# Another static order of instructions for all five engines, and other PSUM banks, in a two-layer state-space and expert kernel

**Profiler page.** One profiled execution on the slowest core, in us unless ns is written; L12 is line 12 of the kernel. 1 busy time (PEld: TensorE's weight loads), 2 busy tenths in 40 slices (PEclk: granted clock), 3 DMA queues, 4 the chain that ended last, 5 costly groups with the idle time before them and its releaser, 6 DMA issues.

```text
span 244.7 us, 4590 instructions; the slowest of 8 cores (242.8 to 244.7 us)
## 1 busy us (share of the span) xinstructions
PE 214.1 (87%) x1170; PEld 176.9 (72%) x1170; DVE 175.7 (72%) x355; ACT 184.0 (75%) x443; POOL 127.3 (52%) x175
## 2 busy tenths in 40 slices
...
GB/s 149 244 164 73 230 170 9 35 137 86 7 87 171 68 103 1 164 180 0 171 84 7 86 4 0 3 3 0 0 3 0 0 3 0 1 0 3 1 0 86
DMA packets 6057, 15.49 MB, mean 63 GB/s; under 512 B 848, under 2 KB 2704, under 8 KB 6032
## 3 DMA queue, kind: packets, MB, share of 16 engines
q1 hardware_dynamic: 5600, 14.90, 21.3%
...
## 4 chain that ended last, share of the span: by engine, by line
PE 53%; DVE 18%; ACT 13%; issue 11%; DMA 2%; POOL 1%; DVEq 1%; ACTq 1%; POOLq 0%
PE bank L523 40%; DVE state L1118 8%; PE bank L627 5%; DVE prod L1126 5%; ACT bank L842 5%; ACT xn L732 2%; PE bank L535 2%; DMA V<-in_vecs 2%; PE bank L622 2%; ACT L728 1%; PE bank L660 1%; PE bank L584 1%; DVE xr L1132 1%; PE bank L694 1%; ACT g L877 1%
## 5 line engine op out<-in xcount | busy, mean ns | idle before, releaser
L966 POOL TENSOR_TENSOR state<-du,b_sb 128x512 f32<-128x512 f32 x64 | 81.1, 1280 | 16.2 <-DVE prod L1126 8.2
L1118 DVE TENSOR_TENSOR_SCAN state<-bank,carry,state 128x256 f32<-128x256 f32 x96 | 66.8, 735 | 0.9 <-ACT bank L842 0.7
L842 ACT ACTIVATE bank<-delta,neg_a 128x256 f32<-128x256 f32 x128 | 55.0, 469 | 5.1 <-DVE state L1118 4.6
L1126 DVE TENSOR_TENSOR prod<-state,bank 128x512 f32<-128x512 f32 x64 | 43.0, 672 | 4.8 <-PE bank L622 3.6
L976 POOL TENSOR_TENSOR root<-ssq,minus_half 128x2 f32<-128x2 f32 x20 | 14.5, 724 | 59.6 <-ACT xn L732 59.4
L728 ACT ACT_TABLE_LOAD x29 | 37.2, 1283 | 2.6 <-issue 2.1
L627 PE MATMUL bank<-C,prod 128*128 128x128 f32 x256 | 38.1, 288 | 0.2
L627 PEld LDWEIGHTS bank<-C,prod 128*128 128x128 f32 x256 | 32.3, 150 | 2.6 <-DVE prod L1126 0.9
L523 PE MATMUL bank<-g,H 128*128 128x256 f32 x128 | 29.9, 380 | 0.0
L523 PE MATMUL bank<-h,H 128*128 128x256 f32 x128 | 29.8, 381 | 0.0
L622 PE MATMUL bank<-bc,sel_c 128*128 128x256 bf16 x64 | 18.0, 281 | 10.4 <-DVE prod L1126 10.1
(11 more groups left out here) (140 smaller groups left out, 321.4 us busy)
## 6 DMA issues: line engine op xcount, KB each, us to landing
...
```

The source lines that it names most:

```text
L842: nc.scalar.activation(da_of(k, d), delta[:, d, t0:t0 + T], ACT.Exp, scale=neg_a[:, d * NS + n:d * NS + n + 1]).then_inc(mine(step), 1)
L966: last = nc.gpsimd.tensor_tensor(state[:, k % RING, :, 0:T], du[:, :, t0:t0 + T], b_sb[:, g % SLOTS, None, i * T:(i + 1) * T].to_broadcast ...
L1118: last = nc.vector.tensor_tensor_scan(tile, da_of(k, d), tile, carry[:, n, d:d + 1] if c else 0.0, ALU.mult, ALU.add)
L1126: last = nc.vector.tensor_tensor(prod[:, k % PRODS, :, 0:T], state[:, k % RING, :, 0:T], c_of(k)[:, None, :].to_broadcast([P, ND, T]), ALU ...
```

**Starting point.**

| | before |
|---|---|
| median of 3 runs | 262.23 us (248.72 to 262.82) |
| profiled execution | 246.59 us, span 244.7 us on the slowest core |
| TensorE matmul busy | 214.1 us (87%) |
| VectorE busy | 175.7 us (72%) |
| ScalarE busy | 184.0 us (75%), of it 29 table loads 37.2 us |
| GpSimd busy | 127.3 us (52%) |
| DMA | 15.49 MB, 21.3% of 16 engines on the main queue |

**Computes.**

```python
h = _layernorm(x) * (1 + ca) + sa
x = x + ga * L0_attn(h)      # Mamba block: in-projection, causal conv of 4 taps, silu, delta = softplus,
                             # scan over 256 channels x 16 states, gate silu(z), out-projection, layer norm
h = _layernorm(x) * (1 + cb) + sb
x = x + gb * L0_ffn(h)       # silu(w1 h) * (w2 h), then h1, gelu, h2, gelu, w3; 512 hidden
h = _layernorm(x) * (1 + ca) + sa
x = x + ga * L1_attn(h)      # gated linear recurrence in blocks of 16 positions
h = _layernorm(x) * (1 + cb) + sb
x = x + gb * L1_ffn(h)       # 8 experts of rank 64, the top 2 of each token
```

**Modification.** All five lists are permuted, and most steps of TensorE that are not of a tick get another bank. Each list holds the same steps as before; no operation, shape or buffer in SBUF is changed. `D` is the list of DMA on the queue of SyncE: `x` input chunks, `w` pieces of weights (0, 1: `w12`; 2, 3: `h1`; 4, 5: `h2`; 6, 7: `w3`), `wm` the second part of the modulation weights, `bout` and `b` the rows of B out to HBM and back. The core of the diff:

```diff
--- before.py
+++ after.py
@@ -83,85 +83,85 @@
 ORDERS = {
     "P": """
-icen.0@5 wcf.0@6 itr.0@5 modp@7 wcf.1@6 conv.0.0@5 conv.0.1@6 dtf.0@7 bc.0@6 icen.1@7 dtf.1@5 z.0.0@6 dt.0.1@5
-itr.1@7 dt.0.0@6 conv.1.0@7 conv.1.1 c.0 z.1.0@6 c.1 c.2 dt.1.0@6 dt.1.1 y0.0 c.3 ys.2 ys.1 ys.0 c.4 bc.1@6 c.5
...
-cen.1.2@5 ys.58 ys.60 c.61 ys.59 h1.2.0@7 c.62 h1.2.1 c.63 ys.62 ys.61 ys.63 tr.1.2@6 cen.0.4@3 turn.3@4
-h1.2.2@6 cen.3.0@4 h1.2.3 tr.0.4@3 cen.1.3@7 tr.3.0@4 lg.0@3 cen.3.1@4 h2.2.0@6 h2.2.2@3 tr.3.1@4 h2.2.3
-gate.3.0@4 gate.3.2@7 up.3.0@0 gate.3.1 gate.3.3 up.3.2@2 up.3.1 up.3.3 tr.1.3@4 h2.2.1 gts.1@2 h1.3.2@4
-h1.3.0@6 h1.3.3 h1.3.1 down.2@4 h2.3.0@6 cen.2.2@4 h2.3.2@2 h2.3.1 tr.2.2@4 h2.3.3 cen.2.3@4 ao.1@6 down.3@2
-cen.1.4@6 cen.3.2@2 tr.2.3@4 e1.0.0@3 tr.1.4@6 tr.3.2@2 lg.1@6 cen.3.3@2 gts.2@4 e1.1.0@6 tr.3.3@2 gts.3@2
-sw.0@6 ao.2@4 e1.0.1@2 cen.2.4@4 e1.1.1@0 ao.3@3 tr.2.4@4 sw.1@7 cen.3.4@3 lg.2@4 e1.2.0@0 e1.2.1@6 tr.3.4@3
-cb.0@0 lg.3@3 e1.3.0@6 e1.3.1@7 sw.2@3 cb.1@6 sw.3@7 cb.2@3 cb.3@7
+icen.0@5 wcf.1@6 itr.0@5 modp@7 wcf.0@6 dtf.1@7 conv.0.1@5 conv.0.0@6 dtf.0@5 bc.0@6 icen.1@5 z.0.0@7 dt.0.1@6
+dt.0.0@7 itr.1@5 z.1.0@5 conv.1.0@6 conv.1.1 c.0 c.1 bc.1@5 c.2 dt.1.0@6 dt.1.1 c.3 c.4 y0.0 ys.2 ys.0 c.5 ys.1
...
+up.2.1 ys.60 ys.58 c.62 ys.61 h1.2.0@7 tr.0.4@1 c.63 ys.62 h1.2.1 ys.63 h1.2.2@3 turn.3@6 e1.0.1@4 cen.3.0@6
+h1.2.3 cen.1.2@7 lg.0@0 tr.3.0@6 h2.2.2@3 cen.3.1@6 h2.2.3 h2.2.0@0 tr.3.1@3 h2.2.1 gate.3.2@3 gate.3.0@6
+up.3.0@1 gate.3.1 up.3.2@0 gate.3.3 up.3.1 up.3.3 down.2@6 tr.1.2@0 h1.3.0@7 h1.3.2@0 h1.3.1 h1.3.3 cen.1.3@7
+cen.2.2@6 h2.3.0@0 h2.3.2@1 h2.3.1 tr.1.3@4 h2.3.3 tr.2.2@0 gts.1@4 down.3@1 cen.2.3@4 cen.3.2@1 sw.0@0 e1.0.0@7
+tr.3.2@1 tr.2.3@7 cen.3.3@1 gts.2@7 ao.1@4 tr.3.3@1 cen.1.4@4 gts.3@1 cb.0@7 ao.2@4 tr.1.4@1 cen.2.4@4 e1.1.1@1
+lg.1@0 ao.3@6 tr.2.4@4 cen.3.4@6 lg.2@4 e1.1.0@0 e1.2.1@3 tr.3.4@6 sw.1@4 lg.3@6 e1.2.0@0 e1.3.1@2 e1.3.0@6
+sw.2@1 sw.3@5 cb.1@4 cb.3@0 cb.2@1
 """,
     "A": """
-cond isq.0 imod.0 wconv.1 nega u.0.0 u.0.1 bcf.0 bch.0 isq.1 inrm.1 zs.0.0 bcm.0 sexp.0 sln.0 imod.1 da.2.1
-da.1.0 da.1.1 da.0.1 da.2.0 da.0.0 u.1 zs.1.0 skip.0.0 da.3.0 da.3.1 da.4.1 da.4.0 da.5.0 da.5.1 da.6.1 skip.0.1
...
-zs.2.0 da.17.0 da.18.1 da.16.1 da.18.0 da.17.1 inrm.3 da.16.0 u.2 da.19.1 bcf.2 da.20.1 da.20.0 da.19.0 ra.2
...
-nrm.1.2 m2.1 sq.0.4 ygc.3 g1.2.0 sq.3.0 nrm.0.4 m4.0 g1.2.1 sq.1.3 sq.3.1 nrm.1.3 m1.3 si.3.0 tt.0 si.3.1 xp.1
-g2.2.1 g2.2.0 g1.3.1 g1.3.0 th.1 ash.1 al.1 sq.2.2 nrm.2.2 g2.3.0 m2.2 g2.3.1 sq.2.3 nrm.2.3 sq.1.4 sq.3.2
-nrm.1.4 xp.2 m4.1 m2.3 sq.3.3 th.2 al.2 ash.2 xp.3 eg.1.0 th.3 sq.2.4 eg.0.0 tt.1 nrm.2.4 eg.0.1 m4.2 eg.1.1
-sq.3.4 eg.2.0 tt.2 eg.2.1 m4.3 tt.3 eg.3.0 eg.3.1
+nega isq.0 cond wconv.1 imod.0 u.0.1 u.0.0 bcf.0 bch.0 isq.1 zs.0.0 inrm.1 sexp.0 imod.1 sln.0 bcm.0 da.0.1
+da.1.0 da.0.0 da.2.0 skip.0.0 da.1.1 da.2.1 u.1 zs.1.0 da.3.1 da.3.0 da.4.1 da.4.0 bcf.1 da.5.1 da.5.0 da.6.1
...
+da.16.0 da.15.1 skip.1.1 inrm.3 u.2 zs.2.0 da.17.1 da.17.0 da.18.0 da.18.1 bcf.2 bch.2 imod.3 da.19.1 ra.2
...
+m4.0 ygc.3 g1.2.0 sq.3.0 g1.2.1 sq.3.1 g2.2.1 sq.1.2 m1.3 g2.2.0 si.3.0 si.3.1 nrm.1.2 m2.1 g1.3.0 g1.3.1 sq.1.3
+sq.2.2 nrm.2.2 nrm.1.3 eg.0.1 xp.1 g2.3.0 g2.3.1 m2.2 th.1 ash.1 al.1 tt.0 sq.2.3 sq.3.2 nrm.2.3 eg.0.0 m2.3
+xp.2 sq.3.3 th.2 al.2 ash.2 xp.3 sq.1.4 th.3 nrm.1.4 m4.1 sq.2.4 nrm.2.4 m4.2 tt.1 sq.3.4 tt.2 eg.1.0 m4.3 tt.3
+eg.1.1 eg.3.0 eg.3.1 eg.2.1 eg.2.0
 """,
     "V": """
...
-sc.60.1 prod.60 gd.2.1 gd.2.0 sc.62.0 prod.61 sc.62.1 sc.63.0 prod.62 sc.63.1 prod.63 x3.0 gy.3 nrm.3.0 x1.3
-top1.0 nrm.3.1 gd.3.0 gd.3.1 top2.0 b2.1 x2.2 asc.1 msk.1 qsc.1 hm.1 x3.1 x2.3 nrm.3.2 wt.0 top1.1 top2.1
-nrm.3.3 b2.2 asc.2 msk.2 qsc.2 hm.2 al.3 b2.3 ash.3 x3.2 asc.3 msk.3 qsc.3 hm.3 wt.1 we.0.0 x3.3 we.0.1 we.1.0
-top1.2 nrm.3.4 we.1.1 top2.2 wt.2 top1.3 top2.3 we.2.0 wt.3 we.2.1 we.3.0 we.3.1 x4.1 x4.2 x4.0 x4.3
...
+sc.59.0 prod.55 sc.57.1 prod.56 hm.0 sc.58.0 prod.57 sc.58.1 x3.0 sc.59.1 prod.58 sc.60.0 prod.59 sc.60.1
+sc.61.0 prod.60 sc.61.1 gd.2.1 prod.61 gd.2.0 sc.62.0 sc.62.1 prod.62 sc.63.0 sc.63.1 prod.63 gy.3 x2.1 nrm.3.0
+top1.0 x1.3 nrm.3.1 top2.0 gd.3.0 gd.3.1 x2.2 x2.3 b2.1 wt.0 nrm.3.2 asc.1 msk.1 we.0.0 qsc.1 hm.1 we.0.1
+nrm.3.3 b2.2 x3.1 asc.2 msk.2 qsc.2 hm.2 b2.3 ash.3 al.3 asc.3 x3.2 msk.3 qsc.3 hm.3 top1.1 x3.3 top2.1 wt.1
+top1.2 nrm.3.4 top2.2 we.1.0 top1.3 top2.3 wt.2 wt.3 we.1.1 we.3.0 x4.0 we.3.1 we.2.0 we.2.1 x4.1 x4.3 x4.2
 """,
...
     "D": """
-x.2 wm x.3 x.1 w.4 w.1 bout.0 b.0 w.0 b.1 b.2 b.3 w.2 bout.1 b.5 b.4 b.6 bout.2 w.3 b.8 b.7 b.9 w.7 b.11 b.10
-w.6 bout.3 w.5 b.13 b.12 b.14 b.15 st.1 st.2 st.0 st.3
+x.1 x.3 w.3 w.6 wm bout.0 b.0 w.7 w.0 b.1 w.2 w.1 b.2 x.2 b.3 bout.1 b.4 b.5 b.6 b.7 w.5 w.4 bout.2 b.8 bout.3
+b.9 b.11 b.10 b.13 b.12 b.15 b.14 st.1 st.3 st.0 st.2
 """
```

More of the change, by code:

```diff
@@ L85 @@
     "P": """
-icen.0@5 wcf.0@6 itr.0@5 modp@7 wcf.1@6 conv.0.0@5 conv.0.1@6 dtf.0@7 bc.0@6 icen.1@7 dtf.1@5 z.0.0@6 dt.0.1@5
-itr.1@7 dt.0.0@6 conv.1.0@7 conv.1.1 c.0 z.1.0@6 c.1 c.2 dt.1.0@6 dt.1.1 y0.0 c.3 ys.2 ys.1 ys.0 c.4 bc.1@6 c.5
-ys.3 c.6 c.7 ys.4 icen.2@6 c.8 outf@7 c.9 ys.7 icen.3@5 ys.5 c.10 ys.6 itr.2@6 mod2@7 c.11 z.2.0@6 ys.8 c.12
-ys.9 ys.11 c.13 ys.10 conv.2.0@6 ys.13 c.14 conv.2.1 c.15 ys.12 ys.14 ys.15 bc.2@6 c.16 dt.2.0@7 c.17 dt.2.1
-c.18 turn.0@6 cen.0.0@6 y0.1 c.19 ys.18 c.20 ys.19 ys.16 ys.17 itr.3@7 c.21 tr.0.0@6 conv.3.0@7 c.22 cen.0.1@6
@@ L106 @@
-cb.0@0 lg.3@3 e1.3.0@6 e1.3.1@7 sw.2@3 cb.1@6 sw.3@7 cb.2@3 cb.3@7
+icen.0@5 wcf.1@6 itr.0@5 modp@7 wcf.0@6 dtf.1@7 conv.0.1@5 conv.0.0@6 dtf.0@5 bc.0@6 icen.1@5 z.0.0@7 dt.0.1@6
+dt.0.0@7 itr.1@5 z.1.0@5 conv.1.0@6 conv.1.1 c.0 c.1 bc.1@5 c.2 dt.1.0@6 dt.1.1 c.3 c.4 y0.0 ys.2 ys.0 c.5 ys.1
+c.6 ys.3 ys.4 ys.5 c.7 icen.2@6 c.8 outf@5 c.9 ys.6 icen.3@7 ys.8 itr.2@6 c.10 ys.9 mod2@5 c.11 conv.2.0@6 c.12
+ys.7 conv.2.1 c.13 ys.12 z.2.0@5 bc.2@6 ys.10 ys.13 itr.3@5 c.14 dt.2.0@7 c.15 ys.14 dt.2.1 ys.11 c.16 ys.15
@@ new lines @@
+z.3.0@5 c.17 turn.0@7 y0.1 ys.16 c.18 cen.0.0@7 c.19 conv.3.0@6 conv.3.1 c.20 tr.0.0@5 ys.19 c.21 ys.18 ys.20
+ys.17 c.22 cen.0.1@5 c.23 dt.3.0@6 c.24 dt.3.1 ys.22 c.25 bc.3@7 ys.23 ys.21 ys.24 tr.0.1@5 c.26 c.27 gate.0.2@5
+gate.0.3 c.28 gate.0.0@6 up.0.2@7 gate.0.1 ys.25 c.29 ys.27 up.0.0@6 up.0.3 ys.26 c.30 up.0.1 ys.28 ys.29 ys.30
+c.31 h1.0.2@7 ys.31 h1.0.3 c.32 turn.1@6 y0.2 h1.0.0@5 c.33 h1.0.1 c.34 ys.33 cen.1.0@6 ys.32 c.35 h2.0.0@7 c.36
+h2.0.2@5 c.37 h2.0.1 c.38 h2.0.3 ys.34 c.39 tr.1.0@7 ys.35 c.40 down.0@5 cen.1.1@7 ys.36 ys.38 cen.0.2@5 c.41
@@ new lines @@
+ys.37 ys.40 ys.39 c.42 tr.1.1@7 ys.41 c.43 gate.1.0@7 up.1.2@5 tr.0.2@6 c.44 gate.1.1 ys.42 gate.1.2@6 c.45
+gate.1.3 up.1.3 ys.43 c.46 cen.0.3@6 ys.45 up.1.0@7 c.47 up.1.1 ys.46 ys.44 ys.47 tr.0.3@7 c.48 h1.1.2@6
+turn.2@7 gts.0@5 c.49 y0.3 h1.1.3 cen.2.0@7 c.50 h1.1.0@5 ys.49 c.51 h1.1.1 c.52 ys.51 ys.48 ys.50 tr.2.0@7 c.53
+h2.1.2@5 c.54 cen.2.1@7 h2.1.0@6 ys.53 h2.1.3 tr.2.1@7 c.55 h2.1.1 c.56 ys.52 gate.2.2@7 ys.54 c.57 ys.55 ao.0@5
+gate.2.3 ys.57 c.58 gate.2.0@5 ys.56 gate.2.1 c.59 down.1@6 c.60 up.2.2@5 ys.59 up.2.3 up.2.0@7 c.61 cen.0.4@1
@@ L107 @@
+lg.1@0 ao.3@6 tr.2.4@4 cen.3.4@6 lg.2@4 e1.1.0@0 e1.2.1@3 tr.3.4@6 sw.1@4 lg.3@6 e1.2.0@0 e1.3.1@2 e1.3.0@6
+sw.2@1 sw.3@5 cb.1@4 cb.3@0 cb.2@1
 """,
     "A": """
-cond isq.0 imod.0 wconv.1 nega u.0.0 u.0.1 bcf.0 bch.0 isq.1 inrm.1 zs.0.0 bcm.0 sexp.0 sln.0 imod.1 da.2.1
-da.1.0 da.1.1 da.0.1 da.2.0 da.0.0 u.1 zs.1.0 skip.0.0 da.3.0 da.3.1 da.4.1 da.4.0 da.5.0 da.5.1 da.6.1 skip.0.1
-da.6.0 ra.1 da.7.1 da.8.1 da.8.0 da.7.0 da.9.1 da.9.0 sexp.1 sln.1 bcf.1 da.10.0 bch.1 da.10.1 skip.1.1 da.12.1
@@ L112 @@
-da.11.0 da.12.0 isq.2 da.11.1 da.13.1 bcm.1 inrm.2 da.13.0 da.15.0 imod.2 isq.3 da.14.0 skip.1.0 da.14.1 da.15.1
-zs.2.0 da.17.0 da.18.1 da.16.1 da.18.0 da.17.1 inrm.3 da.16.0 u.2 da.19.1 bcf.2 da.20.1 da.20.0 da.19.0 ra.2
-ygc.0 bch.2 da.21.1 da.22.0 sexp.2 da.22.1 sq.0.0 da.21.0 da.23.1 da.23.0 nrm.0.0 sln.2 imod.3 da.24.0 da.24.1
-da.25.1 da.25.0 da.26.0 sq.0.1 bcm.2 da.26.1 da.27.0 da.28.0 da.27.1 nrm.0.1 m1.0 da.28.1 da.29.0 da.29.1
-da.30.1 da.30.0 si.0.0 skip.2.0 zs.3.0 u.3 da.31.0 da.31.1 da.32.0 da.32.1 da.33.1 da.33.0 si.0.1 bcf.3 da.34.1
@@ L117 @@
[L117 to L121, removed]
@@ L122 @@
-da.55.0 da.55.1 th.0 da.56.1 sq.2.0 al.0 da.57.0 da.57.1 nrm.2.0 da.58.0 ash.0 da.58.1 da.59.1 da.59.0 g2.1.1
-g2.1.0 sq.2.1 da.61.0 nrm.2.1 da.61.1 m1.2 da.60.0 da.60.1 si.2.0 si.2.1 da.63.0 da.62.0 da.62.1 sq.1.2 da.63.1
-nrm.1.2 m2.1 sq.0.4 ygc.3 g1.2.0 sq.3.0 nrm.0.4 m4.0 g1.2.1 sq.1.3 sq.3.1 nrm.1.3 m1.3 si.3.0 tt.0 si.3.1 xp.1
-g2.2.1 g2.2.0 g1.3.1 g1.3.0 th.1 ash.1 al.1 sq.2.2 nrm.2.2 g2.3.0 m2.2 g2.3.1 sq.2.3 nrm.2.3 sq.1.4 sq.3.2
-nrm.1.4 xp.2 m4.1 m2.3 sq.3.3 th.2 al.2 ash.2 xp.3 eg.1.0 th.3 sq.2.4 eg.0.0 tt.1 nrm.2.4 eg.0.1 m4.2 eg.1.1
@@ L127 @@
-sq.3.4 eg.2.0 tt.2 eg.2.1 m4.3 tt.3 eg.3.0 eg.3.1
+nega isq.0 cond wconv.1 imod.0 u.0.1 u.0.0 bcf.0 bch.0 isq.1 zs.0.0 inrm.1 sexp.0 imod.1 sln.0 bcm.0 da.0.1
+da.1.0 da.0.0 da.2.0 skip.0.0 da.1.1 da.2.1 u.1 zs.1.0 da.3.1 da.3.0 da.4.1 da.4.0 bcf.1 da.5.1 da.5.0 da.6.1
```

(33 more changed lines are left out.)

22 lines of the change are left out of this document (12 added, 10 removed).

**Predicted.** VectorE was taken to bound the earlier ticks, TensorE their second half and most after. 244.7 - 1 - 2 = 241.7 us of span, some 243.6 us as an execution; forecast 244.5 us, from 239 to 258.

**After the run.** New time over old: 1.0147, so slower.

| | before | after |
|---|---|---|
| time, median | 255.75 us (248.72 to 262.82, 4 runs) | 252.62 us (252.34 to 252.99, 4 runs) |
| ratio of comparable runs, 95% interval | 1 | 1.0147 [1.0118, 1.0176]: 1.5% slower, within 2% |
| profiled execution | 246.59 us, span 244.7 us | 252.67 us, span 250.6 us |
| TensorE matmul busy | 214.1 us | 218.2 us, same 1170 matmuls |
| ScalarE's table loads | 29, 37.2 us | 26, 33.4 us |

What follows compares the result with a forecast made beforehand.

Steps and rivals of the forecast that it cites:

- the ticks could only lose the few tenths that were idle in them: In the ticks, VectorE's then TensorE's full stretches keep their steps and lose only idle tenths; put at 0.
- 19.90 of 20 us busy on VectorE: Ticks from 60 to 80 us: VectorE's busy time, read as the bound there; change put at 0.
- The slower rival: Ticks: permuted VectorE and GpSimd lists meet new waits, 0.1 us in each of 64, 251 us; over 2% slower: 0.17.
- Table loads: On ScalarE: 26 loads for 29 at 1.28 us each; only the input stage's counts, perhaps 1 us.
- The one in the input stage: Table load saved in the input stage, where ScalarE is busy 9.47 of 10 us; perhaps 1 us.
- Behind the last tick: From 200 to 220 us TensorE idles 2.4 us; `cb.0`, 3.71 us, fills most of the `ao.2` wait, 2 us net.
- The order of DMA: Input loads: the new order brings `x.1` first; put at 0.

**Why the prediction was wrong.**

The prediction was 244.5 us, a little faster; the kernel took 252.62 us and was 1.5% slower, with a ratio of 1.0147 [1.0118, 1.0176]. Spans below are medians over the cores whose granted TensorE clock had a mean above 0.94. A tick is one of the 64 steps of the scan.

- **The main cause, which the prediction passed over.** It said that the ticks could only lose the few tenths that were idle in them, since each engine keeps its steps, and put 0 there. That step failed. In the new lists and banks one transpose of chunk 0, `tr.0.0`, takes PSUM bank 5 behind `z.3.0` (a projection of chunk 3), whose reader `zs.3.0` stands late in ScalarE's list, behind four decays and a table load. TensorE stood 3.53 us for it at 76 to 80 us, with VectorE behind it, and its granted clock was then at half, 1.2 GHz, for 6.8 us on six of the eight cores and for 3.4 on two. With `tr.0.0` in another bank, and three more banks renamed to fit, the span was 244.1 us, where the changed kernel has 248.55 and the old one 244.05: the net loss goes with this wait. A wait of 4.23 us put at the same place of the old kernel took it from 244.05 to 249.4 us.
- **The clock was missing from the sum.** With TensorE kept busy in the wait by matmuls of no use, and the wait just as long, the span was 246.25 us, 2.3 us less than without them. So about half of the 4.45 us is TensorE's half clock behind the wait and not the wait; by the stretch from the first product to the end of the ticks alone it is a third, 1.8 us of 5.1. Six of the eight cores also had a second fall of the clock, 3.4 us at half near 95 us, which neither the old kernel nor the one with the banks renamed has; what it costs by itself wasn't measured. The Trainium skill, page "TensorE: Matmul & The Clock Gate", section "HAM oscillation — how this bites in real kernels", has the pattern, there with waits for DMA: a wait lets the clock fall and the work behind it starts at half. The trace agrees: adding up one product (`ys.19`) behind the wait took 1.06 us, and 0.60 us where TensorE had been kept busy. The same section of the Trainium skill reckons the extra time as half-clock time x (1 - 1.2/2.4), which makes an estimate of 3.4 us of the 6.8 us here; the measured 1.8 to 2.3 us are less, and some 1.5 us of the 6.8 lay in the wait, where no work was slowed.
- **A stretch that is full in the old kernel isn't safe.** The prediction took 19.90 of 20 us busy on VectorE as proof that nothing could change there. It shows how little was idle in the old order; what a new order adds in waits has no such bound. From 60 to 100 us VectorE's busy time fell from 39.7 to 33.4 us.
- **The slower rival had a near time and the wrong mechanism.** It gave 251 us, from 0.1 us of new waits of VectorE and GpSimd in each of 64 ticks. With the one bank wait removed the loss was gone, though TensorE's waits for VectorE's products in the ticks stayed (9.7 us in all, 9.6 in the changed kernel, 7.9 in the old one); VectorE's own waits for the spreads of C, 5.6 us in the changed kernel, fell to 1.8 us with it. That the rival's time was near is luck.
- **Table loads: right in number, nothing clear in time.** 26 for 29, as counted. The one in the input stage was to give 1 us; the first product started at a median of 29.2 us over the eight cores (28.2 to 30.5), before at 29.5 (28.4 to 30.2), which is less than the cores differ. The term had been put on the strength of ScalarE's busy time from 20 to 30 us (9.47 of 10, 9.50 now). Busy time doesn't say that the end of the stage waits for ScalarE, and the loads that the new order saved or moved were those at 12.7 and 14.2 us, where ScalarE was busy 8.62 of the first 20 us.
- **Behind the last tick: the mechanism was right, the size wrong.** The expert product `cb.0` put ahead of `ao.2` was to give 2 us net, with 3.7 us for one such product. The row read was two of them (x16); one is x8 and 1.9 us. Put back to its old place it cost 1.2 to 1.4 us. The stage as a whole gained little: from the first step behind the last tick to the end it took 71.4 us, and 242.9 - 171.3 = 71.6 us on a core of the old kernel whose clock stayed at 1.00 in it, so the rest of the new order loses there about what `cb.0` gains. Where it does isn't shown. On the old kernel's slowest core the stage took 73.3 us, with a granted clock of 0.83 from 220 to 230 us.
- **The forecast and its range.** The terms added up to 243.6 us; the 244.5 us forecast has 0.9 us more, without a term. The order of DMA, put at 0, changed little: TensorE waited 4.9 us for the input chunks, before 4.7. The range had its upper end far above for another reason, the spread of the times before; the measured 252.62 us lies in it, and within 2% was what the prediction held most likely, but the direction was missed.
